# First attention: the feed-forward's weights quantized on GpSimd, and the last two value means in one sum

**Profiler page.** How to read it: one execution, slowest core, us unless ns; L and a number is a source line. 1 busy time by engine, 2 the same in 40 slices (tenths; PEclk the granted TensorE clock), 3 DMA queues, 4 the chain that set the end, 5 groups by cost and what they waited for, 6 DMA issues and landing times. The chain is left out here.

```text
span 307.6 us, 5693 instructions; the slowest of 8 cores (296.9 to 307.6 us)
## 1 busy us (share of the span) xinstructions
PE 225.3 (73%) x2020; PEld 143.0 (46%) x2020; DVE 219.7 (71%) x525; ACT 177.8 (58%) x353; POOL 106.8 (35%) x158
## 2 busy tenths in 40 slices
PE   0078567994999999401566527889998669999996
PEld 0023234552545555300222104448798447888875
DVE  5569999879465878887299997683661744877782
ACT  1636683873546978553798828645461126856740
POOL 7700255057034663652765310076900000012211
PEclk9999998998557999955598855895999576999999
DMA  2979120010000000000569805200000000700001
GB/s 75 268 200 323 37 56 2 2 27 28 0 2 0 3 2 3 0 0 14 71 181 320 103 26 81 39 2 2 2 2 4 0 0 2 278 1 1 2 0 34
DMA packets 28184, 16.85 MB, mean 55 GB/s; under 512 B 16572, under 2 KB 24612, under 8 KB 27876
## 3 DMA queue, kind: packets, MB, share of 16 engines
q1 hardware_dynamic: 26828, 15.97, 19.9%
q10 hardware_dynamic: 1328, 0.53, 0.8%
HBM read 15.62 MB, written 0.87 MB: 54 GB/s over the span
## 5 line engine op out<-in xcount | busy, mean ns | idle before, releaser
L704 PE MATMUL banks<-q_masked,context 64*64 64x256 f32 x256 | 40.7, 445 | 0.0
L1707 POOL TENSOR_TENSOR KT<-KT,stage_xt 128x512 f32<-128x512 f32 x6 | 7.8, 1296 | 71.2 <-DVE stage_xt L1736 71.2
L850 ACT ACTIVATE decay<-banks 128x512 f32<-128x512 f32 x32 | 19.0, 597 | 17.4 <-PE banks L712 17.0
L722 PE MATMUL banks<-values,c_t 128*64 128x34 f32 x512 | 23.5, 241 | 6.6 <-DVE c_t L493 6.6
L1785 ACT ACTIVATE W_raw<-banks,b_cols 128x512 f32<-128x512 f32 x32 | 21.1, 686 | 11.2 <-PE banks L1807 9.5
L493 DVE TENSOR_TENSOR c_t<-banks,decay 128x512 f32<-128x512 f32 x32 | 21.8, 688 | 7.8 <-PE banks L722 3.7
L722 PEld LDWEIGHTS banks<-values,c_t 128*64 128x64 f32 x512 | 19.8, 153 | 14.8 <-DVE c_t L493 7.8
L786 ACT ACTIVATE q_masked<-q_masked,q_mask 128x512 f32<-128x512 f32 x32 | 22.7, 728 | 0.0
L704 PEld LDWEIGHTS banks<-q_masked,context 64*64 64x64 f32 x256 | 17.4, 151 | 9.2 <-issue 3.7
L84 DVE BATCH_NORM_STATS2 row_stats<-X 128x6 f32<-128x128 f32 x72 | 15.4, 280 | 7.5 <-DMA X<-in_x_dram 4.3
L1727 DVE TENSOR_TENSOR h_l<-W_raw,h_h 128x512 fp32r<-128x512 f32 x32 | 20.6, 683 | 0.0
(11 more groups left out here) (350 smaller groups left out, 600.5 us busy)
## 6 DMA issues: line engine op xcount, KB each, us to landing
context<-in_ctx_t_dram SPq DMA_DIRECT2D x4, 512.0 KB, 13.6
C<-in_ctx_v_dram SPq DMA_DIRECT2D x4, 512.0 KB, 7.1
W_raw<-in_W_dram SPq DMA_DIRECT2D x1, 2048.0 KB, 9.9
C<-weight_dram SPq DMA_DIRECT2D x2, 1024.0 KB, 6.2
X<-in_x_dram SPq DMA_DIRECT2D x3, 512.0 KB, 11.6
pos_right<-pos_dram SPq DMA_DIRECT2D x12, 64.0 KB
X<-in_x_dram ACTq DMA_DIRECT2D x1, 512.0 KB, 15.0
CT<-in_ctx_t_dram SPq DMA_DIRECT2D x1, 256.0 KB, 4.0
```

The lines of the kernel that those rows point to most:

```text
L704: ins = pe.matmul(out[half, :, c, :], context[half, tokens], m.q_masked[half, :, tokens], start=True, stop=True)
L722: ins = pe.matmul(banks[6 + n % 2][S * c:S * (c + 1), 2 * W * k:2 * W * (k + 1)], m.c_t[n % 2][:, P * k + S * c:P * k + S * (c + 1)], tile ...
L850: act.activation(m.decay[n % len(m.decay)][:, :], banks[4 + n % 2], ACT.Exp).then_inc(sm.exped, 1)
```

**Old kernel.**

| what | before |
|---|---|
| time, median of 3 runs | 310.75 us (308.16 to 315.21) |
| profiled execution: its time | 309.29 us |
| profiled execution: span of the slowest core (core 5) | 307.6 us |
| spans of the 8 cores | 296.9 (core 6) to 307.6 us (core 5) |
| busy, share of the span | PE 73%, DVE 71%, ACT 58%, POOL 35% |
| VectorE's last four passes over gu_raw | 45.89 to 51.82 us: 2.53, 2.17, 0.56 and 0.56 us |
| first product into c_t | 51.85 us |
| core 5, granted TensorE clock, 60 to 70, 70 to 80, 80 to 90, 90 to 100 us | 1.00, 0.77, 0.50, 0.71 |
| core 6, the same stretches | 1.00, 0.83, 1.00, 1.00 |
| core 5, TensorE's clock-up pace: values of two neighbouring tiles | at 67.22 and 69.14 us |
| core 5, at the lower clock | at 82.44 and 85.89 us |
| GpSimd's first instruction of the second half's split | 62.44 us, after 12.23 us idle |

**Reference program.**

```python
log_f = jax.nn.log_sigmoid(fg)
cs = jnp.cumsum(log_f, axis=-1)
log_D = where(causal, cs[..., :, None] - cs[..., None, :], -inf) + ig[..., None, :]
D = jnp.exp(log_D - max_log_D)
C = (qh @ kh.T / sqrt(dh)) * D
h = (C / (maximum(abs(C.sum(-1)), exp(-max_log_D)) + EPS)) @ vh
hn = (h - h.mean(-1)) / jnp.sqrt(var + LN_EPS) * out_w
# the feed-forward behind it takes its three weights like this
scale = jnp.max(jnp.abs(w), axis=1, keepdims=True) / QMAX
w_q = jnp.clip(round(w / scale), -QMAX - 1.0, QMAX) * scale
```

**Patch.** GpSimd now does the four passes over the gate and up weights, the four over the down weights, and the diagonal of the down scales, in one piece between `values(1)` and `split_g(1)`, and only once both halves of `logf` are there (VectorE makes the second behind tile 1). VectorE keeps the maxima and the scales, all of them now ahead of the loop. The value means of the last two quarters, which it made behind tiles 2 and 4, become one reduction of 2,048 elements and one scaling ahead of the loop. The bias of the second half's gates is added ahead of the second value mean instead of behind it.

```diff
@@ gpsimd
+            def quantize_weights(raw, top):
+                rows_step.link(pool.tensor_tensor(raw, raw, top[:, :].unsqueeze(2).to_broadcast(list(raw.shape)), ALU.mult))
+                rows_step.link(pool.tensor_scalar(raw, raw, MAGIC, None, ALU.add))
+                rows_step.link(pool.tensor_scalar(raw, raw, MAGIC + QMAX, MAGIC - QMAX - 1, ALU.min, ALU.max))
+                rows_step.link(pool.tensor_scalar(raw, raw, MAGIC, None, ALU.subtract))
+
             split_g(0)
             values(0)
             values(1)
+            pool.wait_ge(sm.weight_scales, 2)
+            pool.wait_ge(sm.logf, 2)
+            quantize_weights(m.gu_raw, m.gu_top)
+            quantize_weights(m.dn_raw, m.dn_top)
+            rows_step.link(pool.tensor_scalar(m.dn_diag, m.ident[:, :], m.dn_scale[:, 0:1], None, ALU.mult))
+            pool.sem_inc(sm.whole_weights, 1)
             split_g(1)
@@ vector
+            def late_value_means():
+                dve.wait_ge(sm.c_in[2], 16)
+                dve.wait_ge(sm.c_in[3], 16)
+                mean = m.value_mean[:, QT * NH0 * 2:]
+                step.link(dve.tensor_reduce(mean, m.C[:, QT * 2:, :].rearrange("p i (h d) -> p (i h) d", d=DH0), AX, ALU.add))
+                dve.tensor_scalar(mean, mean, 1.0 / DH0, None, ALU.mult).then_inc(sm.value_mean, 2)
...
-            def quantize_weights(at):
...
+            def weight_scales(raw, top, scale):
+                step.link(dve.tensor_reduce(top[:, :], raw, AX, ALU.max, apply_absolute_value=True))
+                step.link(dve.tensor_scalar(scale[:, :], top[:, :], 1.0 / QMAX, None, ALU.mult))
+                dve.reciprocal(top[:, :], scale[:, :]).then_inc(sm.weight_scales, 1)
...
             value_mean(0)
-            value_mean(1)
+            dve.wait_ge(m.ffn0_loaded, 80)
+            weight_scales(m.gu_raw, m.gu_top, m.gu_scale)
             dve.wait_ge(sm.bias_in, 64)
             dve.wait_ge(sm.gates_done, GROUPS)
             dve.tensor_scalar(m.gate_strips[:, 1, :], strip_banks[1], m.gate_bias[:, 0:1], None, ALU.add).then_inc(sm.strips_out[1], 1)
-            for part in range(5):
-                quantize_weights(part)
+            value_mean(1)
+            weight_scales(m.dn_raw, m.dn_top, m.dn_scale)
+            late_value_means()
...
                 if n == 1:
                     log_forget(1)
-                if n in (2, 4):
-                    value_mean(2 + (n == 4))
                 if n == 3:
                     log_gates(1)
                 if n == 5:
                     running_max(1)
                 if n == 7:
                     row_max(1)
-                    quantize_weights(5)
-                if n == 8:
-                    quantize_weights(6)
-                    quantize_weights(7)
```

More of the change, by code:

```diff
@@ L1973, in build @@
                             "log1p", "logf", "summed", "g", "g_max_order", "max_order_turned", "g_turned", "gmax", "gmax_turned", "g_high", "g_split", "gmax_split", "g_out", "gmax_out",
-                            "row_max", "cumsum_out", "built", "exp_max", "scored", "decayed", "exped", "weighed", "av_done", "sums_out", "head_var",
+                            "row_max", "cumsum_out", "built", "weight_scales", "exp_max", "scored", "decayed", "exped", "weighed", "av_done", "sums_out", "head_var",
                             "head_root", "hidden", "scaled", "x_added", "pool", "row_stats", "normal", "x_normed", "whole_weights", "turned_weights", x_in=4, c_in=4, ct_in=4, strips_out=2, rows_in=2)
```

**Forecast.** TensorE was taken to set the pace of the first attention's loop. The pause of 4.4 us and the lower clock's 9.2 us gave 13.6 us at most; 9 of the 14 us were taken: 302 us, range 296 to 308.5.

**Effect.** New time over old: 0.952, so faster.

| what | before | after |
|---|---|---|
| time, median of 4 runs | 311.51 us (308.16 to 315.21) | 295.38 us (295.15 to 296.09) |
| ratio to before, 95% interval | | 0.952 (0.944 to 0.960) |
| span of the slowest core in the profiled execution | 307.6 us (core 5) | 294.4 us (core 1) |
| spans of all cores | 296.9 to 307.6 us | 289.4 to 294.4 us |
| first to last product into `c_t`, cores 0 to 7, us | 72.1, 65.7, 74.6, 69.1, 70.5, 72.0, 65.7, 67.9 | 60.0, 59.5, 59.7, 59.5, 59.7, 59.8, 59.3, 59.5 |

The turned gates are TensorE's last transposes ahead of the loop; the first values are its product for tile 0, and both times are starts.

A forecast was written before the change was run, and what follows sets the result against it.

The forecast's parts named there:

- The main cause: First attention's loop, behind tile 8: VectorE's down passes and diagonal collide with GpSimd, TensorE stands still 4.42 us at tile 9.
- The pause and its clock: Loop from tile 9, slowest core: 4.4 us of pause, plus 9.2 us for six tiles if the clock follows it.
- That caution: Loop of the slowest core: only 9 of the 14 us taken, as the clock may fall elsewhere.
- Core 6, whose clock had come back early: Loop on core 6, at the low clock for a much shorter time: to gain only about 5 us.
- The start of the loop: Ahead of the loop VectorE sheds four passes, 5.8 us, but takes up other work: 0.7 us gained at the first product.
- The rival: Clock falls early in the loop anyway, only the pause is saved: 307 us, no change; chance within 2% 0.32.
- GpSimd's new work: GpSimd, nine added instructions: 9 us from about 54 to 63 us, late rows slipping 1 to 2 us.

**Why the prediction named the main cause and put the time too high.**

**The main cause.** Before, VectorE had three passes over the down weights and a diagonal to do behind tile 8 of the first attention. The last two passes and the diagonal were each held until the GpSimd instruction of that moment ended, on every core alike: 2.21, 1.97 and 1.85 us for work that takes 0.34, 0.34 and 0.29 us when GpSimd is idle. That left TensorE standing for 4.42 us on all eight cores, and behind it six of them ran at a lower clock past 80 us, where a tile takes 3.45 us instead of 1.92. The changed kernel has neither. The shown number: with only the place of these last passes changed, behind tile 12, and every one of them still on VectorE, the kernel took 299.98 us where the one before took 312.38 (ratio 0.969, 0.951 to 0.987), though one of its four runs, left out of the ratio, took 311.78. The Trainium skill, page "SBUF — State Buffer", section "SBUF: two separate sides", says that the two engines share a pair of ports, which is an exclusive lock: of a GpSimd instruction and a VectorE instruction that is in a 2-port performance mode or has two inputs in SBUF, the one that starts first has the pair for the whole instruction, and the other is blocked. The trace agrees: the pass that began at 68.80 us ended at 71.01, just behind GpSimd's 70.81. Not every instruction of VectorE is caught: in the changed kernel (core 1) a reduction that began at 73.07 us, inside GpSimd's scaling of 71.43 to 73.62 us, took its usual 1.22 us.

**The pause and its clock: right, and mis-sized.** The prediction put 4.4 us for the pause and up to 9.2 us for six tiles at the lower clock, and then took 9 of these 13.6 us, as the clock might fall elsewhere. It didn't: the loop of the slowest core went from 72.0 to 59.5 us, 12.5 us. That caution is the term that was mis-sized. The forecast was 302 us, 310.75 less 9, and 295.38 were measured, 0.6 us under the range of 296 to 308.5. Unrounded it was 6.4 us too high: 3.5 are this term and 0.7 lie outside the loop. The other 2.2 are between profiled executions and medians: the profiled one before took 309.29 us where the median was 310.75, the one after 296.09 where it was 295.38. Core 6, whose clock had come back early, was given 5 us, and its loop became 6.3 us shorter. That the clock follows the pause was shown apart from any collision: with five plain reductions put behind tile 8 TensorE stood still for 2.80 us, the clock fell, on two cores for some 3 us and on six for longer, and the kernel took 304.52 us instead of 295.38 (two sets of runs, the kernel before at 312.38 in the one and 311.51 in the other). The Trainium skill, page "TensorE: Matmul & The Clock Gate", section "HAM oscillation — how this bites in real kernels", tells of this pattern, waits between bursts of matmuls that put TensorE back to its half clock. The traces agree on the fall, 1.00 to 0.50.

**The start of the loop: wrong size, and a wrong role.** The prediction gave the work shed ahead of the loop 0.7 us. From the turned gates (TensorE's last transposes ahead of the loop) to the first values it was 8.08 to 8.25 us before on every core, and is 6.1 to 6.4 now on six, some 2 us less, and 7.9 and 8.0 on two. In the first product of the slowest cores this isn't seen (51.9 us on core 5 before, 52.1 on core 1 after), as the gates were turned 2.2 us later on the second; why, no run settles. Its worth is another: it keeps TensorE from waiting at the start. Before, TensorE waited 1.3 to 3.4 us ahead of its first values on every core, and on the core with the longest loop (core 2, 74.6 us) that wait was 3.40 us and the clock behind it 0.66 from 50 to 60 us. Now it waits on one core alone, 1.27 us. With three reductions added ahead of the loop, 3.2 us, the changed kernel took 309.50 us, as much as the kernel before (ratio 0.997): in the profiled execution two cores ran the loop's first 20 to 35 us at the lower clock, and in each of its four executions another core was the slowest. With the down weights alone moved to GpSimd and 0.83 us added ahead of the loop, it took 311.58 us; with these 0.83 us moved behind tile 1, 300.50.

**The rival.** The strongest way to the other side was a clock that falls early in the loop anyway, 307 us. In the changed kernel it didn't come about: all cores were at 0.96 to 1.00 from 50 to 110 us. But it was the right fear: it is what happened in both kernels that started later (309.50 and 311.58 us), and it cost more than forecast.

**GpSimd's new work: under-estimated, harmless.** 9 us were forecast, from 1.96 us for 1,024 elements; it took 11.4. GpSimd's next work, the split for the second half's rows, slipped 4.6 us, not 1 to 2, and nothing in the loop waited for it.

**What stays open.** The whole change (ratio 0.952) against the passes moved behind tile 12 (0.969) or everything but the down weights (0.964): the intervals overlap, and how the last 2 to 5 us divide between the gate and up passes, the merged means and the diagonal was not settled. The slowest cores' traces show where they lay against the passes moved behind tile 12: 8.24 and 6.42 us from the turned gates to the first values, and 61.2 and 59.5 us in the loop, whose clock there was 0.83 from 50 to 60 us behind a wait of 3.39 us. Nor was it settled what decides which cores fall: with the down weights alone moved, waits of 2.6 us at the start brought the lower clock for 18 to 50 us on three cores of one execution and not on a fourth.

**What to carry to other kernels.**

Where two engines can hold each other up, look at each instruction's duration against the same instruction elsewhere, and at when it ends: one that takes 2.21 us in place of 0.34 and ends with another engine's is waiting, though it counts as busy; moving it by four tiles brought back most of what moving it off the engine did (ratio 0.969 beside 0.952). Price a pause of TensorE by the granted clock of the 50 us behind it, not by its length, and on every core, since the slowest one decides. Before adding even 1 us ahead of a loop that keeps TensorE full, see whether TensorE waits there.

**What the runs showed of the hardware that I had not expected.**

- The lower clock can outlast the wait that it follows by far. Core 6 of the kernel with only the down weights moved had 0.50 from 60 to 100 us, with TensorE busy for 10.00 of every 10 us; it did 74 to 77 matmuls in 10 us instead of some 130.
- The same pause has different prices on different cores of one execution: after 2.80 us on all eight, the 32 tiles took 63.8 us on core 1 and 69.5 on core 4.
- On GpSimd the two passes that only add or subtract a constant took 2.15 and 2.14 us for 768 elements, and the one with two operations, minimum and maximum, 0.83 us. The down weights show the same: 1.13, 1.09 and 0.48 us for 352 elements. No run here explains it.
